# Two attention and mixture-of-experts layers on one core: slot lists made by matrix products, tokens gathered slot by slot, the shared expert split 14 and 2

## The chip, the core and the metric

The kernel runs on one core of one Trainium2 chip. Its five engines work in order of their own programs and wait for each other through semaphores: TensorE (PE in the profile, its weight loads PEld), VectorE (DVE), ScalarE (ACT), GpSimd (POOL) and SyncE (SP), which issues most DMAs. The metric is device time in microseconds, the median of several runs. The kernel before takes 1062.16 us (1062.04 to 1063.85 in three runs).

## The reference

The input x has 16 sequences of 128 tokens of width 256, so 2048 tokens. Each of two layers does a cross attention and then a feed-forward part with routed experts:

```
x = x + attention0(layernorm(x), ctx)          # 16 heads of 16, with bias and masks
x = x + moe0(layernorm(x))                     # 14 experts, hidden 512, top 2 per token, clipped sum
x = x + attention1(layernorm(x), ctx)
x = x + moe1(layernorm(x))                     # one shared expert and 8 routed ones, hidden 1024, top 2
```

For each token the two best experts are taken from the router's logits h @ Wr, with weights from a softmax of two. An expert is gelu(h @ W1 + b1) @ W2 + b2. The result of a token is the weighted sum of its two experts (in layer 1 plus the shared expert's output). Everything is float32.

## The kernel before

The program is a row of stages with a barrier of all engines between them (`end_phase`): setup; attention of layer 0; `route_and_project` (layer 0's routing, beside the keys and values of layer 1); `experts` of layer 0; attention of layer 1; `shared_expert` for the token blocks 0 to 10, with layer 1's routing; `experts` of layer 1; `shared_expert` for the blocks 11 to 15, which also adds the routed outputs and stores the result.

A block is 128 tokens, one per partition. A slot is 128 places for tokens of one expert; each expert's tokens fill as many slots as they need, 45 slots in layer 0 and 39 in layer 1. Routing computes for each (token, choice) its row in the list of slots (`rows`) and for each slot its expert (`expert`). This is `route_slots` (L1297 on) on DVE: a chain of small operations, with two matrix products on PE (`route_ranks`) that count tokens.

How tokens get to slots and back:

- In the routing stage POOL issues 32 indirect DMAs (`send_rows`, L1481), one for each block and choice, that scatter normed rows of `Hn` into the DRAM tensor `slot_rows`. This tensor is zeroed before, in 15 pieces that SP issues in attention 0 (L359).
- In `experts` SP loads a slot's 128 rows (L1690). PE transposes them (`turn`, L1709), DVE copies them out (L1775) and brings the expert's W1 in pieces (L1783), PE multiplies (`up`, L1724), ACT applies gelu (L1766), PE multiplies again (`down`, L1734), DVE adds the bias (L1794), and POOL stores the slot's outputs in `slot_outputs` with a plain DMA (L1697). PE's order for slot n is up(n+1), turn(n+2), down(n).
- In attention 1 and in the last stage POOL gathers each block's two expert outputs with two indirect DMAs (`fetch`, L849 and L1533).

In the first shared stage PE's order for block n is up(n+1) (L1565), turn(n+2) (L1556), down(n) (L1574), with `route_ranks` after up(1). POOL adds the shared bias to X (L1541) and then scatters rows. DVE does `route_slots` and then one add for each block (L1637). SP loads 16 MB of expert weights. In the last stage DVE adds two routed outputs for each of the 16 blocks (L1625, L1628), and SP stores each block when it is done. In `route_and_project` each block is: load of a context block and one expert's W1 by SP, transpose (L1438), `project` (L1447, L1450), ACT's copy out (`kv_out`, L1420), store by SP (L1403).

The order on each engine is the order in which the code is written; a wait holds up all that follows on that engine.

## Time and profile before

The profiled execution took 1061.51 us, of which the span from first to last instruction is 1059.8 us. The stages, read from the trace:

| stage | from, us | to, us | PE busy | POOL busy | DMA share |
|---|---|---|---|---|---|
| attention 0 | 24.30 | 207.80 | 169.69 | 122.79 | 0.62 |
| routing of layer 0, keys and values | 208.90 | 274.20 | 37.51 | 31.41 | 0.76 |
| experts of layer 0 (45 slots) | 274.20 | 450.80 | 170.40 | 26.87 | 0.20 |
| start of attention 1 | 450.80 | 475.00 | 0.01 | 14.44 | 0.28 |
| attention 1 | 475.00 | 626.50 | 135.86 | 95.76 | 0.21 |
| shared expert, blocks 0 to 10, routing of layer 1 | 626.50 | 711.60 | 83.41 | 42.29 | 0.70 |
| experts of layer 1 (39 slots) | 717.40 | 1006.00 | 286.96 | 30.43 | 0.10 |
| shared expert, blocks 11 to 15, sum and store | 1011.00 | 1059.80 | 38.48 | 31.25 | 0.44 |

Times are microseconds from the span's start. Busy time is the sum of the engine's instructions in that stretch; the issue of plain DMAs by SP isn't counted. A stage in which PE is busy nearly all the time can't get shorter by what other engines do; in one with a low PE share some other chain sets the end. One fp32 product is two instruction records on PE.

### The profile page before, as it was taken

The numbers are of one execution on the slowest core, as the hardware profiler recorded it, in microseconds if no ns is written. First come the engines' busy times: TensorE is split into PE (matmuls) and PEld (weight loads), VectorE is DVE, ScalarE is ACT, GpSimd is POOL, SyncE is SP. The second block draws the span as 40 slices with busy tenths as digits, with TensorE's granted clock in tenths as the row PEclk, the third lists the DMA queues.
The fourth block names the chain that finished last, engine by engine and source line by source line (L and its number), as shares of the span: only waits on it lengthen the run. The fifth ranks groups of instructions, "written<-read, shape, count | busy, mean of one in ns | idle before, by whom it ended". The sixth has DMA issues, their size and how long they took to land. (4 is left out here: it accounts for less than half of the span.)

```text
span 1059.8 us, 25503 instructions
## 1 busy us (share of the span) xinstructions
PE 929.0 (88%) x7292; PEld 816.8 (77%) x7293; DVE 468.6 (44%) x1969; ACT 500.8 (47%) x1425; POOL 400.5 (38%) x559
## 2 busy tenths in 40 slices
PE   2799999685499999908999969989999999999976
PEld 2678777474499999806777759978999999999876
DVE  3577877640133344327999852003232232322224
ACT  2577777322233333307989834434343343443332
POOL 2777767227111111166886446600011110110155
PEclk9899999989699999958999989998999999999988
DMA  5976674079122222124221029900110111111034
GB/s 181 301 228 213 196 219 140 20 276 360 55 70 69 69 69 69 60 75 152 65 63 43 19 97 386 351 11 31 36 37 33 40 35 35 40 34 35 20 110 135
DMA packets 108215, 118.60 MB, mean 112 GB/s; under 512 B 10328, under 2 KB 93034, under 8 KB 107882
## 3 DMA queue, kind: packets, MB, share of 16 engines
q1 hardware_dynamic: 97056, 89.48, 26.2%
q0 software_dynamic: 10176, 27.80, 7.7%
q8 instruction: 39, 0.64, 0.2%
q10 hardware_dynamic: 906, 0.37, 0.1%
q14 instruction: 38, 0.31, 0.1%
HBM read 86.02 MB, written 31.59 MB: 111 GB/s over the span
## 5 line engine op out<-in xcount | busy, mean ns | idle before, releaser
L1724 PEld LDWEIGHTS experts_bank<-xT,wp 128*128 128x128 f32 x1968 | 236.2, 195 | 8.9 <-issue 4.3
L1724 PE MATMUL experts_bank<-xT,wp 128*128 128x128 f32 x1968 | 237.3, 278 | 3.7 <-DVE wp L1783 3.7
L1697 POOL DMA_DIRECT2D slot_outputs<-yb x84 | 57.7, 687 | 444.6 <-DVE yb L1794 444.6
L1766 ACT ACTIVATE Hn<-experts_bank,vecT 128x128 f32<-128x128 f32 x312 | 114.5, 367 | 170.5 <-PE experts_bank L1724 149.6
L1734 PE MATMUL experts_bank<-w,Hn 128*128 x624 | 142.6, 382 | 0.0
L1783 DVE COPY wp<-w 128x1024 f32 x123 | 86.9, 708 | 101.4 <-PE experts_bank L1724 100.3
L1794 DVE TENSOR_TENSOR yb<-experts_bank,b 128x256 f32<-128x256 f32 x84 | 35.7, 425 | 209.6 <-PE experts_bank L1734 178.0
L1734 PEld LDWEIGHTS experts_bank<-w,Hn 128*128 128x128 f32 x624 | 115.5, 190 | 15.7 <-issue 0.2
L1766 ACT ACTIVATE hid<-experts_bank,vecT 128x128 f32<-128x128 f32 x180 | 65.9, 367 | 104.2 <-PE experts_bank L1724 94.5
L1734 PE MATMUL experts_bank<-w,hid 128*128 x360 | 85.0, 379 | 0.0
L1039 ACT ACTIVATE E<-U,mn 128x128 f32<-128x128 f32 x256 | 81.1, 393 | 3.2 <-DVE mn L1106 3.2
L592 ACT ACTIVATE E<-U,mn 128x128 f32<-128x128 f32 x256 | 79.9, 400 | 0.0
L1481 POOL DMA_INDIRECT slot_rows<-Hn,rows x64 | 61.8, 966 | 44.7 <-DVE rows L1361 25.8
L378 POOL TENSOR_TENSOR fs<-fs,amb 128x1024 f32<-128x1024 f32 x32 | 75.6, 2362 | 1.2 <-DMA fs<-in_fside_Bx16xSxS_dram 1.2
L1603 ACT ACTIVATE hid<-shared_bank,vecT 128x128 f32<-128x128 f32 x128 | 46.9, 367 | 53.2 <-PE shared_bank L1565 45.4
L1734 PEld LDWEIGHTS experts_bank<-w,hid 128*128 128x128 f32 x360 | 65.0, 190 | 7.0
L1565 PEld LDWEIGHTS shared_bank<-xT,w_shared 128*128 128x128 f32 x512 | 63.2, 203 | 0.6
L1565 PE MATMUL shared_bank<-xT,w_shared 128*128 128x128 f32 x512 | 63.2, 285 | 0.0
L1106 DVE CUSTOM_DVE_ANT_0 U<-attn_bank,M 128x128 f32<-128x128 f32 x256 | 56.5, 286 | 9.3 <-PE attn_bank L919 9.3
L661 DVE CUSTOM_DVE_ANT_0 U<-attn_bank,fs 128x128 f32<-128x128 f32 x256 | 56.4, 286 | 5.7 <-PE attn_bank L464 5.7
L1775 DVE COPY xT<-experts_bank 128x256 f32<-128x256 f32 x84 | 34.8, 414 | 52.3 <-PE experts_bank L1709 52.2
L1574 PE MATMUL shared_bank<-w_shared,hid 128*128 128x256 f32 x256 | 57.6, 379 | 0.0
(221 smaller groups left out, 1423.7 us busy)
## 6 DMA issues: line engine op xcount, KB each, us to landing
fs<-in_fside_Bx16xSxS_dram SPq DMA_DIRECT2D x32, 512.0 KB, 4.2
w<-in_L_ffn_w_dram SPq DMA_DIRECT2D x28, 512.0 KB, 5.8
rows<-slot_rows SPq DMA_DIRECT2D x84, 128.0 KB, 2.0
slot_outputs<-yb POOLq DMA_DIRECT2D x84, 128.0 KB, 2.3
w<-in_L_ffn_Wfc_dram SPq DMA_DIRECT2D x8, 1024.0 KB
w<-in_L_ffn_Wproj_dram SPq DMA_DIRECT2D x8, 1024.0 KB
slot_rows<-zeros SPq DMA_DIRECT2D x15, 384.0 KB, 6.2
ctx<-in_ctx_dram SPq DMA_DIRECT2D x32, 128.0 KB, 5.8
```

The source lines that it names most:

```text
L378: pool.tensor_tensor(fs[b % 2][:, heads], fs[b % 2][:, heads], bcast(amb[:, b:b + 1], [P, 8, P]), ALU.add).then_inc(bias_ready[half], 1)
L592: last = act.activation(E_[:, h], U[:, h], ACT.Exp, bias=mn[b % 2][:, h:h + 1], scale=-1.0)
L1039: last = act.activation(E_[:, h], U[:, h], ACT.Exp, bias=mn[b % 2][:, h:h + 1], scale=-1.0)
L1106: last = dve.tensor_tensor_reduce(U[:, h], scores_of(h), c["M1"][:], -1.0, BIG, ALU.add, ALU.min, mn[b % 2][:, h:h + 1])
L1481: pool.indirect_dma_start(out=c["xg"], out_offset=bass.IndirectOffsetOnAxis(ap=routing["rows"][:, j, b:b + 1].bitcast(U32), axis=0), in_=c ...
L1565: last = pe.matmul(HB[f % 4][:, 0:P], w1[:, i, f * P:(f + 1) * P], xT[n % 2][:, i], start=(i == 0), stop=(i == DC - 1))
L1574: last = pe.matmul(Y[n % 2][:, 0:D], hid[n % 2][:, f], w2[:, f], start=(f == 0), stop=(f == FC - 1))
L1697: pool.dma_start(row_block(c["yg"], n), yb[par][:]).then_inc(y_stored[par], 16)
L1724: last = pe.matmul(HB[f % 4][:, 0:P], piece[:, i, (f % CF) * P:(f % CF + 1) * P], xT[par][:, i], start=(i == 0), stop=(i == DC - 1))
L1734: last = pe.matmul(Y[par][:, 0:D], hid[par][:, f], weights["w2"][:, bass.ds(e * (FC * D) + f * D, D)], start=(f == 0), stop=(f == FC - 1))
L1766: act.activation(hid[par][:, f], HB[f % 4][:, 0:P], moe.act, bias=bias).then_inc(hid_ready, 1)
L1783: dve.tensor_copy(wp[par if NP == 1 else q][:], of[:, :, q * PIECE:(q + 1) * PIECE]).then_inc(wp_ready, 1)
```

## The change

Nothing in what is computed changes. The order of data movement does:

- `slot_rows`, its zeroing and `send_rows` go. SP stores each block's normed rows in token order in a DRAM tensor `token_rows` during both attentions (`store_h`).
- The routing stage now turns the list round: for each slot place it computes the token that belongs there (`src`) and where its output goes (`dst`). For each (block, choice) DVE writes a 128 x 128 matrix of 0 and 1 with a 1 at the token's place within its slot (`mark_places`), POOL writes a 128 x slots matrix with the token's code in its slot's column (`mark_slots`), and PE adds up the 32 products of the two in PSUM (`invert_places`). `slot_rows` on DVE makes `src` and `dst` from the sum. In layer 0 this goes in 8 chunks of 4 products, with two buffers, behind `project` of blocks 5 to 12. In layer 1 it goes in 32 chunks of one product, with four buffers that reuse routing tables, all of them behind down(2).
- In `experts` POOL gathers each slot's tokens with an indirect DMA (`gather`, issued up to four slots ahead but with two row buffers) and scatters the slot's outputs to token order with another (`scatter`). SP does nothing there.
- In attention 1 and the last stage SP loads both outputs of a block with one plain DMA (256 KB).
- The shared expert's blocks are split 14 and 2 instead of 11 and 5.
- In `route_and_project` ACT does `ctx_out(0)` before the exponential of the router, and the kv buffers lie in weights no longer used.

The diff, cut to its core:

```diff
-SHARED_FIRST = 11
-ZERO_PARTS = 15
+SHARED_FIRST = 14
+CHUNK = 4
+AHEAD = 4
...
-        c["xg"] = nc.dram_tensor("slot_rows", (max_slots(14) * P, D), F32, kind="Internal").ap()
+        c["hn"] = nc.dram_tensor("token_rows", (B * P, D), F32, kind="Internal").ap()
         c["kv"] = nc.dram_tensor("keys_values", (B, P, 2 * D), F32, kind="Internal").ap()
-        c["yg"] = nc.dram_tensor("slot_outputs", (max_slots(14) * P, D), F32, kind="Internal").ap()
+        c["yg"] = nc.dram_tensor("token_outputs", (TOPK * B * P + max_slots(14) * P, D), F32, kind="Internal").ap()
+        c["hn_stored"] = [nc.alloc_semaphore(f"hn_stored{layer}") for layer in range(2)]
...
+            def store_h(b):
+                sp.wait_ge(h_ready, b + 1)
+                sp.dma_start(token_rows(c["hn"], b), c["Hn"][:, b]).then_inc(c["hn_stored"][0], 16)
...
-                if b < ZERO_PARTS:
-                    some = slice(b * slots // ZERO_PARTS, (b + 1) * slots // ZERO_PARTS)
-                    sp.dma_start(c["xg"].rearrange("(p r) d -> p r d", p=P)[:, some],
-                                 bcast(c["zeros"][:].rearrange("p (r d) -> p r d", r=1),
-                                       [P, some.stop - some.start, D])).then_inc(c["slots_zeroed"], 16)
+                if has(b - 5):
+                    store_h(b - 5)
+            for b in range(B - 5, B):
+                store_h(b)
...
+            def fetch(b):
+                if b >= 4:
+                    sp.wait_ge(xadd_ready, b - 3)
+                sp.dma_start(y[b % 4][:], token_outputs(c["yg"], b)).then_inc(y_got[b % 4], 16)
+            def store_h(b):
+                sp.wait_ge(h_ready, b + 1)
+                sp.dma_start(token_rows(c["hn"], b), c["Hn"][:, b]).then_inc(c["hn_stored"][1], 16)
+            fetch(0)
+            fetch(1)
             sp.wait_ge(kzero_ready, 2)
...
+                if b == 0:
+                    fetch(2)
+                    fetch(3)
+                if has(b + 4):
+                    fetch(b + 4)
+                if has(b - 5):
+                    store_h(b - 5)
...
-        "rows": keep("rows", [P, TOPK, B], I32),
+        "src": keep("src", [P, moe.slots], I32),
+        "dst": keep("dst", [P, moe.slots], I32),
...
-    dve.tensor_copy(routing["rows"][:], rowf[:]).then_inc(rows_ready, 1)
+    link(dve.tensor_scalar(r["start"][:], rowf[:], 1.0 / P, 0.5 / P - 0.5, ALU.mult, ALU.add))
+    link(dve.tensor_scalar(r["start"][:], r["start"][:], ROUND, ROUND, ALU.add, ALU.subtract))
+    link(dve.tensor_scalar(r["start"][:], r["start"][:], float(P), None, ALU.mult))
+    dve.tensor_tensor(r["place"][:], rowf[:], r["start"][:], ALU.subtract).then_inc(start_ready, 1)
...
+def place_chunks(r):
+    size = r["is_place"][0].shape[1]
+    return [(j, q * size) for q in range(B // size) for j in range(TOPK)]
...
+def mark_places(dve, r, n, start_ready, place_ready, inverted):
+    j, b = place_chunks(r)[n]
+    to = r["is_place"][n % len(r["is_place"])]
+    if n == 0:
+        dve.wait_ge(start_ready, 1)
+    if n >= len(r["is_place"]):
+        dve.wait_ge(inverted, n - len(r["is_place"]) + 1)
+    dve.tensor_tensor(to, bcast(r["iota_p"][:].rearrange("p (o s) -> p o s", o=1), to.shape),
+                      bcast(r["place"][:, j, b:b + to.shape[1]].rearrange("p (b o) -> p b o", o=1), to.shape),
+                      ALU.is_equal).then_inc(place_ready, 1)
+def mark_slots(pool, r, n, start_ready, slot_ready, inverted):
+    j, b = place_chunks(r)[n]
+    to = r["in_slot"][n % len(r["in_slot"])]
+    if n == 0:
+        pool.wait_ge(start_ready, 1)
+    if n >= len(r["in_slot"]):
+        pool.wait_ge(inverted, n - len(r["in_slot"]) + 1)
+    for i in range(to.shape[1]):
+        last = pool.tensor_scalar(to[:, i], r["first_row"][:], r["start"][:, j, b + i:b + i + 1],
+                                  r["code"][:, j, b + i:b + i + 1], ALU.is_equal, ALU.mult)
+    last.then_inc(slot_ready, 1)
+def invert_places(pe, r, n, T, place_ready, slot_ready, inverted):
+    ring, size = len(r["is_place"]), r["is_place"][0].shape[1]
+    pe.wait_ge(place_ready, n + 1)
+    pe.wait_ge(slot_ready, n + 1)
+    for i in range(size):
+        last = pe.matmul(T, r["is_place"][n % ring][:, i], r["in_slot"][n % ring][:, i],
+                         start=(n == 0 and i == 0), stop=(n == TOPK * B // size - 1 and i == size - 1))
+    last.then_inc(inverted, 1)
+def slot_rows(dve, routing, r, T, inverted, made):
+    dve.wait_ge(inverted, len(place_chunks(r)))
+    dve.tensor_scalar(r["row"][:], T, 1.0, 0.0, ALU.subtract, ALU.max)
+    dve.tensor_scalar(r["late"][:], T, B * P + 0.5, float(B * P), ALU.is_gt, ALU.mult)
+    dve.tensor_scalar(r["pad"][:], T, 0.5, None, ALU.is_lt).then_inc(made, 1)
+    dve.wait_ge(made, 1)
+    dve.tensor_tensor(r["late"][:], r["row"][:], r["late"][:], ALU.subtract)
+    dve.tensor_tensor(r["pad"][:], r["pad"][:], r["pad_row"][:], ALU.mult).then_inc(made, 1)
+    dve.wait_ge(made, 2)
+    dve.tensor_tensor(r["pad"][:], r["pad"][:], r["row"][:], ALU.add).then_inc(made, 1)
+    dve.tensor_copy(routing["src"][:], r["late"][:])
+    dve.wait_ge(made, 3)
+    dve.tensor_copy(routing["dst"][:], r["pad"][:])
...
+                if 5 <= b < 5 + len(place_chunks(r)):
+                    invert_places(pe, r, b - 5, T, place_ready, slot_ready, inverted)
...
-            pool.wait_ge(c["slots_zeroed"], 16 * ZERO_PARTS)
-            pool.wait_ge(rows_ready, 1)
-            for b in range(B):
-                send_rows(pool, c, routing, b, rows_sent)
-            pool.wait_ge(rows_sent, 16 * TOPK * B)
+            for n in range(len(place_chunks(r))):
+                mark_slots(pool, r, n, start_ready, slot_ready, inverted)
...
+            r["is_place"] = [r[k][:].rearrange("p b e -> p (b e)")[:, 0:P].rearrange("p (o s) -> p o s", o=1)
+                             for k in ("cnt", "pre", "both", "pos")]
+            r["in_slot"] = [k[:].rearrange("p b e -> p (b e)")[:, 0:moe.slots].rearrange("p (o s) -> p o s", o=1)
+                            for k in (r["hot"][0], r["hot"][1], r["tmp"], r["over"])]
...
+                for b in range(4):
+                    sp.dma_start(y[b][:], token_outputs(c["yg"], b)).then_inc(routed_got[b], 16)
                 for b in range(B):
                     sp.wait_ge(routed_added, b + 1)
+                    if b + 4 < B:
+                        sp.dma_start(y[b % 4][:], token_outputs(c["yg"], b + 4)).then_inc(routed_got[b % 4], 16)
...
+                if begins and n == 2:
+                    for i in range(len(place_chunks(r))):
+                        invert_places(pe, r, i, slots_of, place_ready, slot_ready, inverted)
...
+                    if n == 2:
+                        for i in range(len(place_chunks(r))):
+                            mark_places(dve, r, i, start_ready, place_ready, inverted)
+                        slot_rows(dve, routing, r, slots_of, inverted, made)
                     add_shared(n)
...
+                    if b == lo - 4:
+                        for n in range(N - 1):
+                            add_shared(n)
                     add_routed(b)
-                    if b % 3 == 2 and b // 3 < N - 1:
-                        add_shared(b // 3)
...
-                sp.dma_start(rows[par][:], row_block(c["xg"], n)).then_inc(rows_loaded[par], 16)
-            paired(sp, n_slots, get)
         @block.gpsimd
         def _(pool):
-            def store(n, par, k):
+            def gather(n):
+                if n >= 2:
+                    pool.wait_ge(xT_done, n - 1)
+                pool.indirect_dma_start(out=rows[n % 2][:], out_offset=None, in_=c["hn"], in_offset=bass.IndirectOffsetOnAxis(
+                    ap=routing["src"][:, n:n + 1].bitcast(U32), axis=0)).then_inc(rows_loaded[n % 2], 16)
+            def scatter(n):
                 pool.wait_ge(y_ready, n + 1)
-                pool.dma_start(row_block(c["yg"], n), yb[par][:]).then_inc(y_stored[par], 16)
-            paired(pool, n_slots, store)
+                pool.indirect_dma_start(out=c["yg"], out_offset=bass.IndirectOffsetOnAxis(
+                    ap=routing["dst"][:, n:n + 1].bitcast(U32), axis=0), in_=yb[n % 2][:], in_offset=None
+                    ).then_inc(y_stored[n % 2], 16)
+            pool.wait_ge(c["hn_stored"][moe.layer], 16 * B)
+            for n in range(AHEAD):
+                gather(n)
+            for n in range(n_slots):
+                if n + AHEAD < n_slots:
+                    gather(n + AHEAD)
+                scatter(n)
...
+def token_rows(rows, b):
+    return rows.rearrange("(b p) d -> b p d", p=P)[b]
+def token_outputs(rows, b):
+    return rows[0:TOPK * B * P].rearrange("(j b p) d -> b p j d", j=TOPK, p=P)[b]
```

What moves on the engines. First PE in `route_and_project`, blocks 4 and 5 of the projections; `ctxT` is the transposed context, `KV` and `C` lie in `route_bank`. Before:

```order
L1447 MATMUL route_bank<-ctxT_174,WT 128x128 x4
L1450 MATMUL route_bank<-WT,ctxT_174 128x256 x2
L1438 MATMUL route_bank<-ident,ctx_172 128x128 x2
L1447 MATMUL route_bank<-ctxT_175,WT 128x128 x4
L1450 MATMUL route_bank<-WT,ctxT_175 128x256 x2
L1438 MATMUL route_bank<-ident,ctx_173 128x128 x2
```

and now, with blocks 5 and 6:

```order
L1527 MATMUL route_bank<-ident,ctx_185 128x128 x2
L1536 MATMUL route_bank<-ctxT_188,WT 128x128 x4
L1539 MATMUL route_bank<-WT,ctxT_188 128x256 x2
L1527 MATMUL route_bank<-ident,ctx_186 128x128 x2
L1433 MATMUL route_bank<-in_slot_181,is_place_179 128x45 x4
L1536 MATMUL route_bank<-ctxT_187,WT 128x128 x4
L1539 MATMUL route_bank<-WT,ctxT_187 128x256 x2
L1527 MATMUL route_bank<-ident,ctx_183 128x128 x2
L1433 MATMUL route_bank<-in_slot_182,is_place_180 128x45 x4
```

Behind the transpose that follows each projection of blocks 5 to 12 stand four products of `is_place` and `in_slot`; what was back to back before now waits there for DVE and POOL.

PE in the first shared stage, around down(2). Before:

```order
L1565 MATMUL shared_bank<-xT_335,w_shared 128x128 x16
L1556 MATMUL shared_bank<-ident,Hn 128x128 x2
L1574 MATMUL shared_bank<-w_shared,hid_336 128x256 x8
L1565 MATMUL shared_bank<-xT_334,w_shared 128x128 x16
L1556 MATMUL shared_bank<-ident,Hn 128x128 x2
L1574 MATMUL shared_bank<-w_shared,hid_337 128x256 x8
```

and now (`cnt`, `pre`, `both` and `pos` are the four buffers for places, `hot_353`, `hot_354`, `tmp` and `over` those for slots; 28 more products of the same four pairs stand at the dots):

```order
L1647 MATMUL shared_bank<-xT_346,w_shared 128x128 x16
L1638 MATMUL shared_bank<-ident,Hn 128x128 x2
L1656 MATMUL shared_bank<-w_shared,hid_347 128x256 x8
L1433 MATMUL shared_bank<-hot_353,cnt 128x39
L1433 MATMUL shared_bank<-hot_354,pre 128x39
L1433 MATMUL shared_bank<-tmp,both 128x39
L1433 MATMUL shared_bank<-over,pos 128x39
...
L1647 MATMUL shared_bank<-xT_345,w_shared 128x128 x16
L1638 MATMUL shared_bank<-ident,Hn 128x128 x2
L1656 MATMUL shared_bank<-w_shared,hid_348 128x256 x8
```

All 32 products of layer 1 stand between down(2) and up(4).

POOL in the same stage, its start. Before:

```order
L1282 IOTA iota_e_359 128x8
L1283 IOTA iota_b_360 128x16
L1284 IOTA iota_s_361 128x39
L1541 TENSOR_TENSOR X_1<-X_1,bias_shared_220 128x256 x16
L1481 DMA slot_rows<-Hn_2,rows_329 5760x256 x32
```

and now:

```order
L1294 IOTA iota_e_370 128x8
L1295 IOTA iota_b_371 128x16
L1296 IOTA iota_s_372 128x39
L1298 IOTA iota_p_373 128x128
L1299 IOTA first_row_374 128x39
L1301 IOTA code_375 128x32
L1302 IOTA pad_row_376 128x39
L1628 TENSOR_TENSOR X_1<-X_1,bias_shared_234 128x256 x16
L1422 TENSOR_SCALAR hot0_353<-first_row_374,start_378,code_375 128x39
L1422 TENSOR_SCALAR hot1_354<-first_row_374,start_378,code_375 128x39
L1422 TENSOR_SCALAR tmp_359<-first_row_374,start_378,code_375 128x39
L1422 TENSOR_SCALAR over_362<-first_row_374,start_378,code_375 128x39
```

The 32 scatters are gone; behind the bias adds stand 32 small operations, one for each product, of which the last 28 wait for a buffer that PE has to free.

## Rows read from the trace of the kernel before

**Rows 1.** Two stages: PE, PEld, DVE, ACT, POOL busy, PE clock, DMA share, GB/s.
```profile
208.90:274.20 65.30, 37.51 (x228) 31.41 (x228) 13.93 (x89) 14.38 (x33) 31.41 (x35) 0.84 0.76 274
...
626.50:711.60 85.10, 83.41 (x554) 78.15 (x554) 18.04 (x98) 37.03 (x102) 42.29 (x51) 0.95 0.70 260
```
**Rows 2.** Timeline of layer 0's routing stage: start us, us, engine, line.
```profile
224.08 1.06 PE L1447 MATMUL route_bank<-ctxT,WT 128*128 128x128 f32 x8
...
226.06 1.06 PE L1447 MATMUL route_bank<-ctxT,WT 128*128 128x128 f32 x8
...
227.53 0.18 DVE L1361 CAST rows<-rowf 128x32 int32<-128x32 f32 x1
...
260.25 0.60 ACT L1420 ACTIVATE kv<-route_bank 128x512 f32<-128x512 f32 x1 [2.21 <-DMA keys_values<-kv]
...
268.19 0.96 POOL L1481 DMA_INDIRECT slot_rows<-Hn,rows  x1 [0.30 <-issue]
```
**Rows 3.** Timeline, small operations of PE, POOL and DVE, alone and side by side.
```profile
185.81 0.52 PE L529 MATMUL attn_bank<-gT,hT 128*128 128x14 f32 x4
...
622.82 0.26 POOL L841 TENSOR_SCALAR nm<-mv,rs 128x1 f32<-128x1 f32 x1
...
623.18 0.56 POOL L843 TENSOR_SCALAR Hn<-X,rs,nm 128x256 f32<-128x256 f32 x1
...
631.31 4.98 POOL L1541 TENSOR_TENSOR X<-X,bias_shared 128x256 f32<-128x256 f32 x7
...
632.11 1.50 DVE L1325 TENSOR_TENSOR hot<-iota_e,ixf 128x128 f32<-128x128 f32 x2
...
643.09 0.29 DVE L1355 TENSOR_TENSOR pos<-shared_bank,pre 128x128 f32<-128x128 f32 x1
```
**Rows 4.** Timeline of the first shared stage, PE.
```profile
646.65 3.62 PE L1574 MATMUL shared_bank<-w_shared,hid 128*128 128x256 f32 x16
...
653.89 3.62 PE L1574 MATMUL shared_bank<-w_shared,hid 128*128 128x256 f32 x16
```
**Rows 5.** Timeline, two slots of layer 0's experts, then layer 1's first products.
```profile
430.39 1.89 PE L1734 MATMUL experts_bank<-w,hid 128*128 x8
...
430.56 0.69 DVE L1783 COPY wp<-w 128x1024 f32 x1 [0.50 <-PE experts_bank L1724]
...
430.72 0.65 POOL L1697 DMA_DIRECT2D slot_outputs<-yb  x1 [3.45 <-DVE yb L1794]
...
434.12 1.89 PE L1734 MATMUL experts_bank<-w,hid 128*128 x8
...
717.38 10.04 PE L1724 MATMUL experts_bank<-xT,wp 128*128 128x128 f32 x64 [1.70 <-DVE wp L1783]
```
**Rows 6.** Timeline of the last stage.
```profile
1012.00 0.66 PE L1556 MATMUL shared_bank<-ident,Hn 128*128 128x128 f32 x2 [7.64 <-PEq L64]
...
1014.38 0.97 POOL L1533 DMA_INDIRECT y<-slot_outputs,rows  x1 [0.30 <-issue]
...
1017.13 0.48 DVE L1625 SCALAR_TENSOR_TENSOR X<-y,w,X 128x256 f32<-128x256 f32 x1 [11.58 <-DMA y<-slot_outputs,rows]
...
1056.65 0.42 DVE L1637 TENSOR_TENSOR X<-X,shared_bank 128x256 f32<-128x256 f32 x1
```
**Rows 7.** Timeline of the start of attention 1.
```profile
460.86 3.63 SPq L813 DMA_DIRECT2D kside<-keys_values  x8
...
470.28 0.48 DVE L1087 SCALAR_TENSOR_TENSOR y<-y,w,Hn 128x256 f32<-128x256 f32 x1 [1.54 <-DMA y<-slot_outputs,rows]
...
474.99 0.69 PE L898 MATMUL attn_bank<-ident,xn 128*128 128x128 f32 x2 [26.27 <-POOL xn L833]
```
**Rows 8.** Timeline of attention 1, PE's score products of three blocks.
```profile
527.84 1.15 PE L919 MATMUL attn_bank<-kside,qT 32*128 32x256 f32 x16 [0.27 <-ACT qT L1031]
...
561.32 1.15 PE L919 MATMUL attn_bank<-kside,qT 32*128 32x256 f32 x16 [0.27 <-ACT qT L1031]
...
569.69 1.15 PE L919 MATMUL attn_bank<-kside,qT 32*128 32x256 f32 x16 [0.27 <-ACT qT L1031]
```

More of the change, by code:

```diff
@@ L23 @@
 BIG = 3.0e38
+ROUND = 1.5 * 2.0 ** 23
 EPS = 1e-5
@@ L746, in attention1 @@
         two, groups = range(2), range(NG)
-        y = [[sb(f"y{i}_{j}", [P, D]) for j in two] for i in range(4)]
+        y = [sb(f"y{i}", [P, TOPK, D]) for i in range(4)]
         xn = [sb(f"xn{i}", [P, D]) for i in two]
@@ L1275, in route_buffers @@
         "iota_e": sb("iota_e", [P, E]), "iota_b": sb("iota_b", [P, B]), "iota_s": sb("iota_s", [P, S]),
+        "iota_p": sb("iota_p", [P, P]), "first_row": sb("first_row", [P, S]), "code": sb("code", [P, TOPK, B]),
+        "pad_row": sb("pad_row", [P, S]), "place": sb("place", [P, TOPK, B]), "start": sb("start", [P, TOPK, B]),
+        "row": sb("row", [P, S]), "late": sb("late", [P, S]), "pad": sb("pad", [P, S]),
     }
@@ L1541, in _ @@
                     pool.tensor_tensor(c["X"][:, b], c["X"][:, b], shared["bias"][:], ALU.add).then_inc(bias_added, 1)
[L1542 to L1548 removed]
+                for n in range(len(place_chunks(r))):
+                    mark_slots(pool, r, n, start_ready, slot_ready, inverted)
         @block.tensor
```

118 lines of the change are left out of this document (45 added, 73 removed).

## The prediction, made before the changed kernel was run

> **What bounds the kernel now.** I read the busy times by stage first, then the timeline of each stage that the change touches, and there the last wait. PE fills the first shared stage: 83.4 of 85.1 us [rows 1]. A block costs it 7.24 us, start to start of down [rows 4], so whatever is put in PE's way there is added to the end. Both expert stages are the same: a slot of layer 0 takes 3.73 us from down to down [rows 5], with no wait. Three stretches are bound by something else. In layer 0's routing stage PE is busy 37.5 of 65.3 us [rows 1]: the last keys and values leave ACT at 260.85, but POOL starts its last scatter at 268.19, and that ends the stage [rows 2]. Attention 1 starts late: PE's first work is at 474.99, behind POOL's gathers and the fourth sum of outputs at 470.28 [rows 7]. In the last stage POOL issues 32 gathers, 0.97 + 0.30 = 1.27 us apart; its end is at 1057.07 by DVE's last add [rows 6], while the five blocks on PE need only 5 x 7.24 = 36 us.
>
> **The change part by part**, against the profiled execution (1061.51 us; the median of the runs is 0.65 higher).
>
> *Routing, layer 0.* The scatters go, so the chain of keys and values sets the end. PE's blocks run 1.98 us apart where nothing holds them (224.08 to 226.06 [rows 2]). Eight of them get four products. Four records of 14 columns take 0.52 us [rows 3], so eight records take 1.04. The first chunk comes late: rows are known at 227.5 [rows 2]; four small DVE operations, the table of slot experts and a first mark of four times 0.29 us [rows 3] end at about 231.3, and the products at 232.3. From there: seven blocks at 3.02, then two at 1.98, and a last projection of 2: PE ends at about 259.4, ACT at 260.1, against 260.85 now. So the products eat what the scatters' traffic cost. The store lands some 3 us later (estimate, from the 2.75 us of a gather [rows 6]), where before the last scatter (268.19 + 2.75) did at 270.9. The end moves from 270.9 to about 263.5: -7.3. Bounds: -4 (the data rate stays the limit, 274 GB/s at a share of 0.76 [rows 1]) and -12 (PE's own 16 blocks and products without a stall).
>
> *Starts and ends of both expert stages.* Two gathers in a row, the second 1.27 us after the first, each 2.75 us from start to landing [rows 6], take the place of two plain loads side by side; DVE brings W1 only behind both transposes. I take +2 at each start, and +0.5 at each end, where the last store becomes a scatter: +5 in all (bounds 2 and 8).
>
> *Inside the expert stages* I take nothing. POOL needs two indirect DMAs per slot, 2 x 1.27 = 2.5 us of 3.73. A gather may start when the transpose two slots earlier is done and has two slots (7.5 us) for its 2.75. Before, POOL's store of 0.65 us was hidden in the same way [rows 5]. If this cover is gone, every 0.1 us per slot costs 4.5 us in layer 0.
>
> *Attention 0.* SP stores 2 MB instead of 5.9 MB of zeros; PE is busy 170 of 184 us there and doesn't wait for SP: nothing. The rows that are stored were made an iteration before, so SP's loads behind the new waits aren't late.
>
> *Attention 1.* POOL's gathers leave its start. SP now fetches blocks 0 and 1, then the keys of block 0 (3.63 us for eight [rows 7]) and v, then blocks 2 and 3: the fourth block is there at about 467.5 by the keys' start at 459.5, so the sum of 470.28 starts some 3 us earlier, and POOL no longer has two gathers (1.27 each) between the statistics and the first normed block. -4 (bounds -2 and -6). In the steady part POOL sheds 2.5 us per block; this buys nothing, since the blocks are 8.37 us apart with gathers ((561.32 - 527.84) / 4) and 8.37 without (to 569.69) [rows 8].
>
> *Shared expert.* Three blocks more in the first stage: 3 x 7.24 = +21.7 [rows 4].
>
> *The 32 products of layer 1.* They stand between down(2) and up(4), and PE does nothing else meanwhile. Their own time is 64 records at 0.13 = 8.3 us [rows 3], 7.0 at the 0.11 that PE reaches elsewhere. But only four chunks are ready; each of the other 28 needs a POOL and a DVE operation after PE frees a buffer. DVE's, 128 x 128, takes 0.29 alone. POOL's lies between 0.26 (one column) and 0.56 (256 columns), for 39 columns about 0.29 [rows 3]. Do they overlap? While POOL added the bias, DVE's 128 x 128 compare took 0.75 us instead of 0.29 (1.50 for two), with POOL's instructions following each other without a gap [rows 3]. So I let them alternate: 28 x 0.58 + 1 = 17.2. Bounds: 7.0 (PE's pace) and 21 (0.7 each, the 0.75 seen). The Trainium skill says the same in "SBUF — State Buffer", section "Who interferes with whom": a DVE instruction with two SBUF inputs and a GpSimd instruction that reads SBUF exclude each other, and the second waits for the whole of the first. By that rule the pair costs its sum; an overlap in full would give 28 x 0.3 + 1 = 9.4. The trace agrees as far as it goes (0.75 against 0.29). Then PE comes out of a stretch with little work: the first 64 records of layer 1's experts took 10.04 us [rows 5], where 34 take 3.62 in a full block (7.24 less down's 3.62 [rows 4]), so up to 3 us more; I add 0.3, since PE isn't idle here. 17.5.
>
> *The last stage.* Before, 1012.0 to 1057.07. Now SP issues four loads at once; the first lands at about 1014.5 (2.75 us at most after 1012.0). DVE then needs two operations of 0.48 us [rows 6] per block, 1.0 with gaps; SP needs two issues per block, and the data, 384 KB per block at 274 / 0.76 = 360 GB/s [rows 1], 1.09 us. Taking 1.12: 1014.5 + 17.9 + 0.5 = 1032.9. PE has two blocks, done by about 1029. -24 (bounds -26, DVE's pace, and -17, 1.5 us per block).
>
> Sum: -7.3 + 5 - 4 + 21.7 + 17.5 - 24 = +8.9, so 1061.51 + 8.9 = 1070.4 for the profiled execution and 1071 for the median.
>
> **The rivals.**
>
> *POOL and DVE overlap in part.* A product at 0.38 us gives 28 x 0.38 + 1 = 11.6 instead of 17.5: 1065. For it: in attention 1 the two engines run side by side without long waits. Against it: the 0.75 us.
>
> *The makers keep up with PE* (the faster end). Place: the products of both layers. If mark operations cost less than PE's 0.22 to 0.26 per product, layer 1's burst is 7.0, and layer 0 has no first stall (-2) and eight chunks at 0.88 (-1.1): -10.4 + 5 - 4 + 21.7 + 7.0 - 24 = -4.7, so 1057.5. It decides below some 0.30 us per product, where burst and the other terms (-11.7) cancel. Against it: POOL's shortest operation here takes 0.26 for a single column, and DVE's 0.29.
>
> *POOL can't keep pace in the expert stages.* If an indirect DMA takes 1.5 us there, both fill 3.6 of the 3.73 us, and with a wait for outputs between them each slot of layer 0 may grow by 0.3: +13.5, so 1085. Against it: POOL's store, issued at 430.72 while DVE copied W1 (430.56 to 431.25), took only 0.65 us [rows 5]. The Trainium skill speaks against this change here ("SBUF — State Buffer", same section: DVE's two-port copies keep GpSimd from writing descriptors for as long as they run); by that rule the store would have ended behind the copy, at 431.8 or later instead of 431.37, and a slot's two issues could grow by the copy's 0.69 us, to 3.2 of 3.73; the trace doesn't agree for this store, and even so it would fit.
>
> *The last stage is bound by latency*, four loads in flight with stores between them in one queue, 1.7 us per block: -15 instead of -24, so 1080.
>
> **How the numbers follow.** The forecast 0.53, partial overlap 0.20, makers keep up 0.13, slow POOL 0.07, slow last stage 0.07. The forecast's own spread is 1064 to 1078. The range leaves out the slowest case and the far end of the fastest: 1059 to 1081. A measurement of this kernel can tell 0.2%, 2.1 us, from no change. Slower: all of the forecast but 0.03, of the partial overlap 0.16, of the last two 0.13: 0.79. Same: 0.06. Faster: 0.15, nearly all from the makers keeping up.
>
> **What would show it.** Right: in the first shared stage a gap between down(2) and up(4) of 16 to 19 us, with POOL's and DVE's marks alternating at 0.58; the stage about 39 us longer; the last stage 21 to 25 us long up to its last add; layer 0's routing stage 6 to 9 us shorter, with the last copy of keys and values still near 260; slots of layer 0 still 3.73 us apart. Wrong: marks that overlap (0.3 to 0.4 per product), an expert stage with PE waiting for rows, or a time under 1062.

## The result, and the profile after

The changed kernel takes 1078.26 us (1077.47 to 1080.03 in eight runs), the kernel before 1062.1 beside it: a ratio of 1.0153, with a 95% interval of 1.0139 to 1.0167. It is slower, as forecast (1071), by 16.2 us where 8.9 were forecast. The profiled execution has a span of 1076.9 us against 1059.8. The forecast range, 1059 to 1081, holds the measured time.

I laid marks through both timelines, at the starts of instructions with which a stage begins or ends. The difference of 17.1 us comes apart so:

| stretch | before, us | after, us | difference | forecast |
|---|---|---|---|---|
| start of the program to the routing stage's first PE | 210.94 | 210.13 | -0.8 | 0 |
| routing stage of layer 0, to the next stage's first instruction | 63.3 | 54.2 | -9.1 | -7.3 |
| from there to the first up | 5.3 | 7.8 | +2.5 | +2 |
| experts 0, first up to last add of outputs | 170.0 | 171.3 | +1.3 | 0 |
| **from there to attention 1's first instruction** | 7.3 | 11.4 | **+4.1** | +0.5 |
| start of attention 1, to its first PE | 18.2 | 13.1 | -5.1 | -4 |
| attention 1, first PE to next stage's first PE | 152.6 | 152.6 | 0 | 0 |
| first shared stage, to its last add | 83.9 | 123.3 | +39.4 | +39.2 |
| from there to the first up of layer 1 | 5.9 | 8.8 | +2.9 | +2 |
| experts 1, first up to last add of outputs | 287.8 | 287.1 | -0.7 | 0 |
| **from there to the last stage's first PE** | 6.9 | 10.6 | **+3.7** | +0.5 |
| last stage, to its last add | 44.7 | 23.5 | -21.2 | -24 |

The table of busy time by stretch for the two stages that [rows 1] show of before: us, then each engine's busy us (and instructions), granted clock, DMA share, GB/s.

```profile
209.30:264.30 55.00, 45.97 (x292) 41.74 (x292) 19.75 (x93) 14.27 (x33) 20.84 (x32) 0.87 0.73 248
619.50:744.30 124.80, 121.61 (x768) 114.58 (x768) 30.45 (x144) 46.76 (x129) 28.85 (x55) 0.91 0.41 144
```

PE is now busy 46 of 55 us in the routing stage (37.5 of 65.3 before), at a granted clock of 0.87. The end of that stage, which answers to [rows 2], in the timeline (start us, us, engine, line, operation, tiles, and in brackets the idle time before and its releaser):

```profile
260.68 0.60 ACT L1509 ACTIVATE WT<-route_bank 128x512 f32<-128x512 f32 x1 [1.16 <-PE route_bank L1539]
264.31 1.28 ACT L1851 ACT_TABLE_LOAD   x1 [3.04 <-PEq L66]
265.07 1.24 POOL L1780 DMA_INDIRECT rows<-token_rows,src  x1 [13.10 <-SPq L1750]
268.07 0.29 PEld L1806 LDWEIGHTS experts_bank<-ident,rows 128*128 128x128 f32 x2 [7.83 <-DMA rows<-token_rows,src]
```

The last copy of keys and values ends at 261.3, and the next stage starts 3.0 us later. The blocks that carry products are 2.87 us apart on PE, with no gap (3.02 were forecast).

The burst of layer 1, in the timelines of PE, DVE and POOL. It runs from 649.77 to 665.38:

```profile
649.77 0.31 PE L1433 MATMUL shared_bank<-hot,cnt 128*128 128x39 f32 x2
...
659.69 0.29 DVE L1408 TENSOR_TENSOR pos<-iota_p,place 128x128 f32<-128x128 f32 x1 [0.20 <-PE shared_bank L1433]
659.86 0.51 POOL L1422 TENSOR_SCALAR tmp<-first_row,start,code 128x39 f32<-128x39 f32 x1
660.19 0.29 DVE L1408 TENSOR_TENSOR cnt<-iota_p,place 128x128 f32<-128x128 f32 x1 [0.20 <-PE shared_bank L1433]
660.35 0.51 POOL L1422 TENSOR_SCALAR over<-first_row,start,code 128x39 f32<-128x39 f32 x1
...
664.96 0.62 PE L1433 MATMUL shared_bank<-over,pos 128*128 128x39 f32 x2
665.38 6.26 PE L1647 MATMUL shared_bank<-xT,w_shared 128*128 128x128 f32 x32
```

From 654 us on, POOL's marks follow each other without a gap, 0.495 us from start to start (five before that are 0.60 apart), and DVE waits 0.20 us before each of its own. The 32 records of the up behind the burst take 6.26 us instead of some 3.8. The busy time by stretch shows the clock, at the burst's start and in its steady part:

```profile
649.77:653.30 3.53, 2.53 (x17) 2.05 (x15) 1.90 (x7) 0.00 (x0) 3.11 (x5) 1.00 1.04 388
655.00:665.00 10.00, 10.00 (x42) 10.00 (x42) 5.31 (x19) 0.00 (x0) 9.81 (x20) 0.50 1.06 380
```

PE, which waits between products for 1.0 of the first 3.5 us, is granted full clock there (2.4 GHz), and half of it (1.2 GHz) later.

The slots of layer 0 are as far apart as in [rows 5] (timeline of PE), 3.73 us from down to down:

```profile
431.76 1.89 PE L1831 MATMUL experts_bank<-w,hid 128*128 x8
433.49 1.95 PE L1821 MATMUL experts_bank<-xT,wp 128*128 128x128 f32 x16
435.27 0.38 PE L1806 MATMUL experts_bank<-ident,rows 128*128 128x128 f32 x2
435.49 1.89 PE L1831 MATMUL experts_bank<-w,hid 128*128 x8
```

The last stage, timeline, and below it the busy time by stretch (this answers to [rows 6]):

```profile
1040.39 0.97 POOL L1785 DMA_INDIRECT token_outputs<-yb,dst  x1 [2.48 <-DVE yb L1891]
1050.22 2.09 SPq L1612 DMA_DIRECT2D y<-token_outputs  x2
1050.27 0.66 PE L1638 MATMUL shared_bank<-ident,Hn 128*128 128x128 f32 x2 [11.34 <-PEq L66]
...
1073.73 0.42 DVE L1722 TENSOR_TENSOR X<-X,shared_bank 128x256 f32<-128x256 f32 x1
```

```profile
1055.00:1060.00 5.00, 5.00 (x42) 5.00 (x41) 3.45 (x8) 3.40 (x11) 0.00 (x0) 0.88 0.91 253
1060.00:1065.00 5.00, 5.00 (x31) 4.54 (x30) 4.33 (x9) 1.43 (x4) 0.00 (x0) 1.00 1.02 312
1065.00:1070.00 5.00, 3.18 (x15) 2.46 (x13) 4.09 (x10) 0.00 (x0) 0.00 (x0) 1.00 0.96 309
```

The first row of the timeline and the third are 9.9 us apart, and once POOL has issued that last scatter no engine is busy between them. That is a wait that I had not forecast. What POOL's sequencer does there is in the view of one line, the stage's end (duration ns min/median/max, then the start in us): first the changed kernel's two expert stages, then the same line of the kernel before.

```profile
L1750 POOLq DRAIN  x1: 7413/7413/7413, 446.7 to 446.7; - x1
...
L1750 POOLq DRAIN  x1: 6425/6425/6425, 1043.0 to 1043.0; - x1
```

```profile
L1660 POOLq DRAIN  x1: 3732/3732/3732, 452.3 to 452.3; - x1
...
L1660 POOLq DRAIN  x1: 3253/3253/3253, 1008.0 to 1008.0; - x1
```

Each stage ends in a drain of every engine's queue, an instruction of its sequencer (`DRAIN`; POOLq is POOL's sequencer). At the barrier all engines wait for the drain that ends last, and in the expert stages that is POOL's. There it starts when the last store has landed, and takes 7.4 and 6.4 us after 90 and 78 DMAs issued by POOL, 3.7 and 3.3 us after 45 and 39. That is 0.082 to 0.083 us per DMA in all four. The growth of the drain is 3.7 and 3.2 us, the rest of the two gaps' growth about 0.5 each, as forecast for the landing of a scatter.

In attention 1 the drain falls with the 32 gathers, by 0.082 us for each; the kernel before first, then the changed one:

```profile
L744 POOLq DRAIN  x1: 3317/3317/3317, 623.1 to 623.1; - x1
...
L747 POOLq DRAIN  x1: 687/687/687, 616.2 to 616.2; - x1
```

The 0.687 us are work of POOL that was still running: a drain that starts before the engine's work is done lasts at least as long as that work. So a drain of 2.66 us without any DMA, at the end of the changed kernel's routing stage, is no exception: it starts at 249.4, with POOL's last four marks, which end at 252.0.

### The profile page after: what moved, and what is told of

Same layout as the page of the kernel before. It is cut to its first block and busy times, and to the rows that moved or that the text cites. A ratio compares the mean times of both kernels' runs of the same rounds, so it can differ in the third digit from the quotient of the medians.

```text
span 1076.9 us, 25284 instructions
## 1 busy us (share of the span) xinstructions
PE 957.7 (89%) x7420; PEld 846.1 (79%) x7421; DVE 487.5 (45%) x2031; ACT 501.3 (47%) x1425; POOL 437.5 (41%) x586
## 5 line engine op out<-in xcount | busy, mean ns | idle before, releaser
L1785 POOL DMA_INDIRECT token_outputs<-yb,dst x84 | 92.7, 1103 | 210.9 <-DVE yb L1891 210.9
L1780 POOL DMA_INDIRECT rows<-token_rows,src x84 | 89.7, 1068 | 176.4 <-SPq L1750 94.0
L1647 PEld LDWEIGHTS shared_bank<-xT,w_shared 128*128 128x128 f32 x512 | 65.8, 210 | 0.6
L1647 PE MATMUL shared_bank<-xT,w_shared 128*128 128x128 f32 x512 | 66.0, 293 | 0.0
L1656 PEld LDWEIGHTS shared_bank<-w_shared,hid 128*128 128x128 f32 x256 | 47.6, 190 | 5.9
```

Source lines behind the costliest of these rows:

```text
L1647: last = pe.matmul(HB[f % 4][:, 0:P], w1[:, i, f * P:(f + 1) * P], xT[n % 2][:, i], start=(i == 0), stop=(i == DC - 1))
L1656: last = pe.matmul(Y[n % 2][:, 0:D], hid[n % 2][:, f], w2[:, f], start=(f == 0), stop=(f == FC - 1))
L1780: pool.indirect_dma_start(out=rows[n % 2][:], out_offset=None, in_=c["hn"], in_offset=bass.IndirectOffsetOnAxis(ap=routing["src"][:, n:n + ...
L1785: pool.indirect_dma_start(out=c["yg"], out_offset=bass.IndirectOffsetOnAxis(ap=routing["dst"][:, n:n + 1].bitcast(U32), axis=0), in_=yb[n ...
```

## The experiments

Theory A, after this reading: the 16 us are the burst (POOL's marks of 0.51 us set its pace), POOL's drains, and a split of the shared expert that gains nothing. Rival B: POOL and DVE exclude each other in the burst, and the long drains belong to indirect DMAs as such. Each expectation below names its own theories. The ratios below are to the kernel before, run on the same chip each time; the changed kernel's is 1.0153.

**The split undone.**

```diff
-SHARED_FIRST = 14
+SHARED_FIRST = 11
```

> The changed kernel with the shared expert split 11 and 5 again; all else stays. It prices the move of three blocks alone. Theory A (PE bounds the first shared stage, DMA data the last one): the first stage loses 3 x 7.24 = 21.7 us. In the last stage of the changed kernel PE starts at 1050.27 and is done at 1068.2 with two blocks, while the outputs' sums go on to 1073.73; three more blocks let PE end at 1068.2 + 21.7 = 1089.9 and the last add at about 1090.6, 16.9 later. Net -4.8: about 1073.5. Theory B (the loads of the outputs did not shorten the last stage at all with 5 blocks, it stays at the 44.65 us it had before): 44.65 - 23.5 = +21.2, net -0.5: about 1077.8.

1079.49 us, ratio 1.0156 (1.0136 to 1.0175): no change, the time of Theory B, but not for its reason, the loads. The first stage lost 21.0 us, the last one gained 22.9 (PE's start at 1028.41 to last add at 1074.79). DVE's timeline there shows why:

```profile
1042.08 0.42 DVE L1722 TENSOR_TENSOR X<-X,shared_bank 128x256 f32<-128x256 f32 x1 [1.70 <-PE shared_bank L1656]
1049.32 0.42 DVE L1722 TENSOR_TENSOR X<-X,shared_bank 128x256 f32<-128x256 f32 x1 [6.82 <-PE shared_bank L1656]
1056.57 0.42 DVE L1722 TENSOR_TENSOR X<-X,shared_bank 128x256 f32<-128x256 f32 x1 [6.83 <-PE shared_bank L1656]
1063.60 0.42 DVE L1722 TENSOR_TENSOR X<-X,shared_bank 128x256 f32<-128x256 f32 x1 [6.61 <-PE shared_bank L1656]
1063.93 0.48 DVE L1710 SCALAR_TENSOR_TENSOR X<-y,w,X 128x256 f32<-128x256 f32 x1
```

It waits for PE's blocks one by one, up to 6.8 us each, and sums the nine remaining blocks only behind them. The changed kernel adds all shared blocks but the last in one place (`if b == lo - 4` in the diff), where the kernel before had them between the sums. So this run doesn't price the split alone: a split of 11 and 5 with the new loads and the old order was not run.

**The products spread.** Four marks and four products behind each of down(2) to down(9).

```diff
-                if begins and n == 2:
-                    for i in range(len(place_chunks(r))):
+                if begins and 2 <= n < 10:
+                    for i in range(4 * (n - 2), 4 * (n - 2) + 4):
                         invert_places(pe, r, i, slots_of, place_ready, slot_ready, inverted)
...
-                    if n == 2:
-                        for i in range(len(place_chunks(r))):
+                    if 2 <= n < 10:
+                        for i in range(4 * (n - 2), 4 * (n - 2) + 4):
                             mark_places(dve, r, i, start_ready, place_ready, inverted)
-                        slot_rows(dve, routing, r, slots_of, inverted, made)
+                    if n == 10:
+                        slot_rows(dve, routing, r, slots_of, inverted, made)
```

> The changed kernel with layer 1's 32 products in 8 groups of 4, behind down(2) to down(9), each group's four marks made while PE works on the block before; the split stays 14 and 2. Theory A (the burst waits for the makers, POOL's mark of 0.51 us above all): the products then cost PE only their own time, 32 x 0.26 = 8.3 us at the 0.52 us for four records, instead of 15.6: -7.3, about 1071. Theory B (the pace of 0.50 us per product is PE's and the handshake's own): no change, about 1078. Theory C (as A, and PE no longer comes out of the burst at half clock, where its first 22 records of up(4) took 5.04 us): up to 2.7 more, about 1068.

1068.42 us, ratio 1.0059 (1.0039 to 1.0078): 10 us gained, Theory C. PE's timeline of one group, and one of POOL's marks that has no operation of DVE beside it:

```profile
658.22 0.31 PE L1433 MATMUL shared_bank<-hot,cnt 128*128 128x39 f32 x2
658.36 0.39 PE L1433 MATMUL shared_bank<-hot,pre 128*128 128x39 f32 x2
658.59 0.39 PE L1433 MATMUL shared_bank<-tmp,both 128*128 128x39 f32 x2
658.81 0.39 PE L1433 MATMUL shared_bank<-over,pos 128*128 128x39 f32 x2
659.03 3.82 PE L1647 MATMUL shared_bank<-xT,w_shared 128*128 128x128 f32 x32
```

```profile
659.96 0.51 POOL L1422 TENSOR_SCALAR tmp<-first_row,start,code 128x39 f32<-128x39 f32 x1
```

A group costs 0.81 us, eight 6.5 instead of 15.6, and the 32 records of up behind it 3.82 instead of 6.26. The stage is 11.1 us shorter, and the granted clock from 649 to 665 us is 1.00 (0.64 in the changed kernel). POOL's mark takes 0.51 us alone too, so in the burst this time holds no wait for DVE.

**One more drain of POOL's queue** in each expert stage, where it is hidden.

```diff
                 scatter(n)
+                if n == n_slots - 4:
+                    pool.drain()
```

> The changed kernel with one more drain of POOL's queue in each expert stage, behind the scatter of the fourth slot from the end, where POOL has no gather left to issue; three scatters follow it. Theory A (the 7.41 and 6.43 us that POOL's drain at the stages' ends takes are about 0.06 us for each software DMA since the last drain, 92 and 76 of them, on top of 1 to 2 us): the added drains take some 6 to 8 us each beside slots of 3.73 and 7.24 us, the end drains fall to 1 to 2 us: -10, about 1068; if POOL's late scatters hold up slots of layer 0, 1 to 3 us of it is lost there. Theory B (the drain is long since it follows an indirect DMA, however many there were): both end drains keep over 5 us, about 1078.

1069.23 us, ratio 1.0056 (1.004 to 1.0072): 9 us gained, Theory A. The new drains (L1797), those at the stages' ends, and DVE's last add of outputs in layer 0:

```profile
L1797 POOLq DRAIN  x1: 8462/8462/8462, 435.8 to 435.8; - x1
...
L1797 POOLq DRAIN  x1: 7613/7613/7613, 1020.0 to 1020.0; - x1
...
L1750 POOLq DRAIN  x1: 302/302/302, 451.5 to 451.5; - x1
...
L1750 POOLq DRAIN  x1: 299/299/299, 1040.4 to 1040.4; - x1
```

```profile
448.23 0.42 DVE L1893 TENSOR_TENSOR yb<-experts_bank,b 128x256 f32<-128x256 f32 x1 [5.28 <-DMA token_outputs<-yb,dst]
```

After three scatters a drain takes 0.30 us, though they are indirect: the number counts, not the last one's kind. (By the end drains the price is 0.082 us with hardly a fixed part, not the 0.06 on top of 1 to 2 us of the expectation. The new drains, behind 87 and 75 DMAs, took 1.3 and 1.5 us more than that price: they start right behind the issue of a scatter that has yet to land.) In layer 1 the way from the last add to the next stage fell from 10.6 to 4.5 us and cost nothing. In layer 0 it gained 7.2 up to attention 1's first PE, but first up to last add grew from 171.3 to 175.4, since the scatters behind the drain were late: DVE waited 5.28 us for a buffer of outputs.

**POOL makes half of layer 1's slot marks**, DVE the others.

```diff
+                            if i % 2:
...
+                                dve.tensor_scalar(r["in_slot"][i % 4][:, 0], r["first_row"][:], r["start"][:, j, b:b + 1],
+                                                  r["code"][:, j, b:b + 1], ALU.is_equal, ALU.mult)
...
-                for n in range(len(place_chunks(r))):
+                for n in range(0, len(place_chunks(r)), 2):
                     mark_slots(pool, r, n, start_ready, slot_ready, inverted)
```

> The changed kernel, but in layer 1 DVE makes the slot marks of every second product itself, so that POOL makes 16 of them instead of 32; nothing else moves. Theory A (the burst's pace is POOL's own 0.51 us for one mark of 39 columns, whatever DVE does): POOL needs 0.26 per product, DVE 0.29 + 0.5 x 0.15 = 0.37, so the burst goes at about 0.39 per product: 12.2 us instead of 15.6, about 1075. Theory B (POOL and DVE exclude each other, as the prediction had it, and POOL's 0.51 holds a wait for DVE): the sum of both per product stays 0.55 to 0.6, burst 15 to 18, about 1078 or above.

1077.17 us, ratio 1.0131 (1.0109 to 1.0153): the interval holds the changed kernel's ratio, so the time alone decides nothing, but the trace does. The burst took 12.7 us (648.33 to 661.01), near Theory A's 12.2, and the stage was 3.1 us shorter. POOL's timeline and PE's:

```profile
654.91 0.61 POOL L1422 TENSOR_SCALAR hot<-first_row,start,code 128x39 f32<-128x39 f32 x1 [0.24 <-PE shared_bank L1436]
655.77 0.61 POOL L1422 TENSOR_SCALAR tmp<-first_row,start,code 128x39 f32<-128x39 f32 x1 [0.24 <-PE shared_bank L1436]
```

```profile
655.04 0.63 PE L1436 MATMUL shared_bank<-tmp,both 128*128 128x39 f32 x2
655.46 0.63 PE L1436 MATMUL shared_bank<-over,pos 128*128 128x39 f32 x2
```

POOL now waits, and PE sets the pace at 0.43 us per product. In the spread kernel's group it needs 0.22. The granted clock from 649 to 665 us is 0.59 here (0.64 in the changed kernel), and 0.50 from 652 to 661, so most of this burst runs at 1.2 GHz. POOL's mark takes 0.61 where DVE works beside it nearly all the time, 0.51 in the changed kernel.

**The split at 13 and 3.**

```diff
-SHARED_FIRST = 14
+SHARED_FIRST = 13
```

> The changed kernel with the shared expert split 13 and 3; all else stays. The run with 11 and 5 showed why its last stage got as long as the first one got shorter: DVE makes the routed sums of blocks 0 to 6, then waits for all of PE's blocks but the last (until 1063.6), and only then sums the other nine blocks at 1.2 us each. Theory A (so the split has its best point where PE's blocks end when the data-bound sums are done): the first stage loses 7.24. In the last stage PE ends 25.2 us after the start; DVE sums nine blocks, adds two shared ones at about 18, sums seven more at 1.2: about 27.3 instead of 23.5. Net -3.4: about 1075. Theory B (DVE's order costs one block's 7.24 for each block moved, whatever the split): no change, 1078.

1076.76 us, ratio 1.0155 (1.014 to 1.017): the interval holds the changed kernel's ratio, so no change, Theory B. The stages show -7.2 in the first and +6.4 in the last: PE was done 23.9 us after its start, the last add came at 29.9. My 27.3 fell short twice: the second shared add came 20.5 us after the start and not 18, and from it to the last add, with seven sums between, it took 9.4 us, with waits of 0.4 and 1.8 us for loads.

**Three edits together** (groups, one drain, 13 and 3), **the same drain in the kernel before**, and **W1 first**.

In the kernel before:

```diff
-            paired(pool, n_slots, store)
+            for n in range(n_slots):
+                store(n, n % 2, n // 2)
+                if n == n_slots - 4:
+                    pool.drain()
```

W1 first, in DVE's part of the expert stages, on top of the three edits:

```diff
-            in_out(0, 0)
-            in_out(1, 1)
             dve.wait_ge(weights["loaded"], 32 * E)
             dve.wait_ge(weights["b2_loaded"], 16)
             bring_w1(0, 0)
+            in_out(0, 0)
+            in_out(1, 1)
             bring_w1(1, 1)
```

> The changed kernel with the three edits together: layer 1's products in 8 groups of 4, one more drain of POOL's queue near the end of each expert stage, and a split of 13 and 3. Theory A (the three act in different places and add up): 1078.3 - 9.9 - 9.1 - 3.4 = about 1056, below both kernels. Theory B (in the shorter first stage the weights' transfers, at a DMA share of 1.0 up to 665 us, become the limit, or the groups and the split share one gain): 1062 or more.

> The kernel before with the same added drain of POOL's queue in its expert stages, behind the store of the fourth slot from the end (POOL's loop over slots is written out for it). Theory A (a drain costs 0.08 us for each software DMA since the last one, plain or indirect): the end drains of 3.73 us (45 stores) and 3.25 us (39) fall to 0.3: -6.4, about 1056. Theory B (only what the indirect DMAs leave behind costs; the kernel before has none in these stages, so its 3.73 and 3.25 are another thing): no change, 1062.

> The kernel of the three edits together, and in both expert stages DVE brings the first slot's W1 before it copies the first two transposes, instead of behind both. Theory A (the late starts, 7.0 and 6.8 us from POOL's first gather to PE's first up, are partly W1 waiting behind the second gather's rows): up starts when the second transpose is done and the first is copied, some 1.9 us earlier in each stage: -3.8 against that kernel. Theory B (the start hangs on the rows alone): no difference from it.

Three edits: 1057.44 us, ratio 0.9965 (0.9953 to 0.9976). Theory A: below the kernel before, and 1.4 above the forecast sum, less than the 3.4 that the split did not bring. The kernel before with the drain: 1056.46, 0.9953 (0.994 to 0.9966), Theory A in kind, -4.7 where I expected -6.4, and its end drains took 0.29 us:

```profile
L1660 POOLq DRAIN  x2: 294/294/294, 452.6 to 1007.1; - x2
```

The gaps behind the two expert stages fell by 3.4 and 3.0 us, which is the 6.4 expected. What is missing in the time lies, by the trace, mostly before layer 1's first up (+0.9) and inside that layer's expert stage (+1.4), and isn't explained. So plain DMAs leave the same debt, and the kernel before paid it too. W1 first: 1054.7, 0.9941 (0.9929 to 0.9953), 2.7 below the three edits where I expected 3.8; from first turn to first up it takes 1.8 and 1.7 us instead of 3.9 and 3.8.

**DVE's order in the last stage, and drains every fifth slot in layer 0**, on top of the four edits.

```diff
                 for b in range(B):
-                    if b == lo - 4:
-                        for n in range(N - 1):
-                            add_shared(n)
+                    if b == 7:
+                        add_shared(0)
+                    if b == 12:
+                        add_shared(1)
                     add_routed(b)
...
-                if n == n_slots - 4:
+                if (n % 5 == 0 and n > 0) if moe.layer == 0 else (n == n_slots - 4):
                     pool.drain()
```

> The kernel of the four edits (groups, one drain, split 13 and 3, W1 first), and in the last stage DVE adds the shared expert's first two blocks between the routed sums of blocks 6 and 7 and of blocks 11 and 12, instead of both before block 9. Theory A (the last stage is held by DVE's order: in the split of 13 and 3 PE was done 23.9 us after its start, and seven routed sums behind it took till 29.9): the routed sums then run ahead of PE, and the stage ends about 1 us after PE, at 26.5: -3.5 against the kernel of the four edits, 1051. Theory B (the loads, 1.26 us per block, hold it): they would be done at about 24 from the start too, so B gives the same end; only a stage that stays at 30 speaks against both, 1054.7.

> The kernel of the four edits, but in layer 0's expert stage POOL drains behind every fifth slot instead of once behind the 42nd. One drain of 90 DMAs' worth took 8.46 us and held up the last outputs: from the first up to the last add of outputs 175.4 us instead of 171.3. Theory A (a drain is 0.08 us per software DMA since the last one, 10 of them here, behind the landing of the last scatter, about 2.5 us): each takes some 3.3 us, as much as a slot can spare before PE or DVE wait; the stretch goes back to about 171.5: -4, about 1051. Theory B (POOL, busy 2.5 of 3.73 us with its two DMAs, can't make up 3.3 us before the next drain): gathers come late, PE waits up to 2 us per drain, 9 of them: up to +14, about 1069.

> The kernel of the four edits with both: DVE's order in the last stage, and a drain every fifth slot in layer 0. Theory A of both: 1054.7 - 3.5 - 4 = about 1047, 1.3% below the kernel before. If only the order helps: 1051 plus what the drains cost.

Order: 1046.61 us, ratio 0.9859 (0.9842 to 0.9875), lower than the 1051 expected; its four runs lie between 1045.8 and 1050.6, and its profiled one, at 1050.6, is 4.0 below that of the four edits. There the last stage takes 26.0 us instead of 30.4, as expected: the last add stands 0.8 behind PE's end. So 4.4 us are the edit's; the rest of the gain isn't located. Both theories gave this end, so the run shows that DVE's order had held the stage at 30, and not whether order or loads come next. Drains: 1050.74, 0.9902 (0.9885 to 0.9918), 4.0 lower. The eight drains of layer 0, and the one at its end:

```profile
L1798 POOLq DRAIN  x8: 3143/3283/3682, 295.6 to 429.5; - x8
```

```profile
L1751 POOLq DRAIN  x1: 373/373/373, 444.8 to 444.8; - x1
```

They take 3.3 us each as expected, and PE doesn't lose the 14 us of Theory B. But from first up to last add it is 173.7 us against 174.5 in the kernel of the four edits, not the 171.5 of Theory A: 0.8 of the 4 us. The rest of the gain lies in stretches that the edit doesn't touch, the start of the program (1.5) and attention 1 (152.8 us against 154.3), so it may be scatter between executions or chips (these three kernels ran on another chip than the four edits) and isn't shown to be the edit's, though the intervals of the ratios are apart. Both: 1046.53, 0.9863 (0.9847 to 0.988), 1.4% below the kernel before and the lowest time together with the order alone. By its trace the last stage is 25.9 us long and layer 0's stretch 173.7. What the frequent drains add to the order isn't settled (0.9859 and 0.9863).

## Why the prediction was right in direction and short by 7.3 us

- *First shared stage*: +39.4 against +39.2, by parts that don't match. The three blocks are as forecast. The burst was 15.6 instead of 17.2, and the clock cost 2.4 (6.26 instead of 3.82 for the up behind it) instead of 0.3. That the sum came out within 0.2 us is luck. The mechanism was named wrongly: I let POOL's 0.29 and DVE's 0.29 alternate; DVE's is 0.29, but POOL's own is 0.51, and they overlap. The step that failed is the price of POOL's mark, interpolated by its 39 columns between 0.26 and 0.56 us [rows 3]. It lay near the upper end. The gap of 16 to 19 us and the pace of 0.58 that were to show the prediction right didn't come.
- *Exclusion of DVE and POOL*, for which the Trainium skill was cited ("SBUF — State Buffer", section "Who interferes with whom"): seen in part only. In layer 0, POOL's mark that runs beside DVE's marks of a whole chunk (128x512, 0.69 us) takes twice its usual 0.52:

```profile
237.96 1.03 POOL L1422 TENSOR_SCALAR in_slot<-first_row,start,code 128x45 f32<-128x45 f32 x1 [2.37 <-PE route_bank L1433]
```

  In layer 1 the one mark beside four of DVE's took 0.90, and those of the half-and-half kernel 0.61, against 0.51. The sum of both, 0.80, was not reached in the steady burst, whose pace is 0.495.
- *Ends of the expert stages*: +0.5 each was forecast for the landing of a scatter; +4.1 and +3.7 came. This is the term that was mis-sized most: 6.8 of the 8.2 us by which the profiled executions lie further apart than forecast (17.1 for 8.9). The stages' starts and ends together came to 13.2 us, beyond the bound of 8. The missing step is the drain at the stage's end, 0.082 us for each DMA that POOL had issued, and the change doubles their number. The drain stands in the trace of before too (3.7 and 3.3 us); I had counted those stage changes as fixed.
- *Routing stage*: the last copy near 260 as forecast (260.68), -9.1 instead of -7.3. The same drain, in the kernel before: I let the stage before end with the last scatter's landing at 270.9, while POOL then drained 32 scatters for 2.7 us. In the changed kernel POOL's drain lies before the last store of keys and values.
- *Last stage*: -21.2 instead of -24. It is bound by data, as in the forecast, but a block takes 1.27 us instead of 1.12 (at a share of 0.96 the engines moved 309 GB/s, not 360), and the first sum starts 3.2 us after the stage, not 2.5.
- *Starts*: +2.5 and +2.9 for +2 each. *Inside the experts*: +1.3 and -0.7 for 0. *Attention 1*: -5.1 for -4, steady part unchanged.

The rivals: none came with its time. That the marks overlap, as the partial overlap had it, did come; its pace of 0.38 us per product didn't, since POOL's own mark takes 0.51. POOL kept pace in the expert stages, though a scatter beside DVE's copy of W1 in layer 0 takes 1.18 us on average, against 0.97 for gathers and scatters with no copy beside them. One figure of the fast rival doesn't follow from its terms: burst and the other terms (-11.7) cancel at (11.7 - 1) / 28 = 0.38 us per product, not at 0.30. The drain was not among the rivals.

## What to carry to other kernels

Look at the gap between a stage's last instruction and the next stage's first, and at what each queue's sequencer does in it: the debt of POOL's DMAs is paid at the next drain, and one drain in an idle place earlier takes it off the path. Work that comes in many small steps between engines belongs in groups behind work that is already there: the same 32 products cost 15.6 us in a row and 6.5 in groups. Before work is moved between stages, read the order of the engine that joins the results; here splits of 11, 13 and 14 blocks gave the same time, since DVE's order took back what each gained. With the better order only 13 and 3 was run.

## What the hardware showed that I had not expected

- A drain of POOL's queue takes 0.082 us per DMA issued by POOL since the last drain, plain or indirect: 45, 39, 90 and 78 of them took 3.73, 3.25, 7.41 and 6.43 us, three took 0.30. All these DMAs move 128 rows of 1 KB; whether the price belongs to the DMA or to its rows was not tried.
- A POOL operation with two per-partition scalars takes 0.51 us for 39 columns and 0.52 for 45, near the 0.56 for 256 columns [rows 3]. What sets this floor was not tried.
- A burst of short products that wait for their makers ends at half clock (granted 1.00 in its first 3.5 us, 0.50 from 655 to 665), and the next 32 records pay 2.4 us.
